# A graph network on one core: the graph transformer's attention as one pass over pairs of an edge block and a 32-node tile, and a merged opening

## The edit

`stage_scores`, `stage_softmax` and `stage_aggregate` of the transformer layer are replaced by one unrolled stage, `stage_attention`. Its unit is a pair of one 128-edge block and one 32-node tile that the block touches: 880 slots in 220 groups of four. For each group it gathers the source rows, transposes them, multiplies them with a 128 x 128 tile of U (4 heads x 32 nodes) that is loaded from DRAM by a tile number read at run time, adds a mask, takes the maximum over the edges on VectorE with a running maximum along the pairs of one tile, exponentiates on ScalarE, transposes back, and multiplies with the same gathered rows; VectorE rescales the node tile's accumulator and adds. Nothing is spilled. The list of pairs is made in earlier stages (`PairPlan` beside the first relational sum, `PairRows` with 16 gathers beside the second relational table), and the stage of the second norm now writes U to DRAM. Besides, the opening's three stages become `stage_begin`, the one-hot masks of the first attention layer and of the last sum are written by eight VectorE instructions of 128 columns instead of one of 1024, and `stage_transformer_end` transposes the small factors once instead of once a tile.

```diff
 R_REL = 8
+TW = 32
+NB = 2 * ST
+TN = -(-N // TW)
+TN4 = 4 * NT
+PC, PB = 8, 110
+PR = PC * PB
+assert NB + TN - 1 <= PR and PR % 4 == 0
+FAR, FLOOR = 2.0 ** 60, 2.0 ** 58
...
+        def stage_begin():
...
+                    dve.wait_ge(s_x, 32)
+                    ch(dve.tensor_reduce(mu, v3(X[:]), AX_X, ALU.add))
+                    ch(dve.tensor_scalar(mu, mu, 1.0 / D, None, ALU.mult))
...
+                    for a, b in GROUPS:
+                        dve.scalar_tensor_tensor(v3(H[:, a * D:b * D]), v3(H[:, a * D:b * D]), 0.0,
+                                                 bc_in(std[:, a:b], D), ALU.max, ALU.mult).then_inc(s_h, 1)
                     dve.wait_ge(s_gath, 256)
...
+                    dve.wait_ge(s_w, 48)
+                    dve.wait_ge(s_ev, 7)
+                    ch(dve.tensor_tensor(v3(srcs), tab[:, :, 0:D], bc_mid(asb, NT), ALU.mult))
+                    dve.tensor_reduce(tab[:, :, D:D + 8], srcs.rearrange("p (t h c) -> p t h c", t=NT, c=16), AX_X,
+                                      ALU.add).then_inc(s_st, 1)
...
+                    transpose_tiles(pe, H, s_h, s_t)
+                    pe.wait_ge(s_w, 48)
+                    project_tiles(pe, HT, w, s_mm, s_te)
                     pe.wait_ge(s_slot, 1)
...
-        def stage_scores(name, heads, table, width, node_tab, node_w, spill, aside=None):
...
-        def stage_softmax(name, heads):
...
-                        dve.tensor_tensor(v3(M[s % 2]), bc_mid(iota_row[:], 8), bc_in(drel[:, 8 * s:8 * s + 8], P),
-                                          ALU.is_equal).then_inc(m_done, 1)
+                        for k in range(8):
+                            ins = dve.tensor_scalar(M[s % 2][:, k * P:(k + 1) * P], iota_row[:],
+                                                    drel[:, 8 * s + k:8 * s + k + 1], None, ALU.is_equal)
+                        ins.then_inc(m_done, 1)
...
-        def stage_gat_table():
...
+                for g in range(7):
+                    n = self.width(g)
+                    self.moved(sp, 4 * g + 2)
+                    self.moved(sp, 4 * g + 3)
+                    sp.dma_start(tab_u[16 * g:16 * g + n // TW].rearrange("t f c -> f t c"),
+                                 self.u[g % 4][:, 0:4 * n].rearrange("f (t c) -> f t c", c=P)).then_inc(self.s_uo[g % 4], 16)
...
+                nc.gpsimd.memset(A[:, 0:TN4 * 129], 0.0)
...
+                pe.wait_ge(self.s_b7e, 4)
+                for g in range(7):
+                    n = self.width(g)
+                    x = HT[:, 512 * g:512 * g + n]
+                    pe.wait_ge(s_te, g + 1)
+                    for h in range(4):
+                        i = 4 * g + h
+                        if i < 7:
+                            pe.wait_ge(s_te, i + 1)
+                        else:
+                            self.moved(pe, i - 7)
+                        nc.tensor.matmul(PS[:, (i % 7) * 512:(i % 7) * 512 + n], self.m[:, h * P:(h + 1) * P], x,
+                                         start=True, stop=True).then_inc(self.s_u, 1)
+                    if g:
+                        pe.wait_ge(self.s_ce, g)
+                    nc.tensor.matmul(PS[0:4, 3584:3584 + n], self.v, x, start=True, stop=True).then_inc(self.s_c, 1)
...
+        def stage_attention():
+
+            NG, RG, RU, W = PR // 4, 12, 6, 129
+            ACC = A[:, 0:TN4 * W]
+            o = TN4 * W
+            G = A[:, o:o + RG * 4 * W]
+            o += RG * 4 * W
+            U = [A[:, o + 512 * i:o + 512 * (i + 1)] for i in range(RU)]
+            o += 512 * RU
+            DB = [A[:, o + 512 * i:o + 512 * (i + 1)] for i in range(3)]
+            MK = [A[:, o + 1536 + 512 * i:o + 2048 + 512 * i] for i in range(3)]
+            o += 3072
+            XT, PT, PB_ = ([A[:, o + 1024 * j + 512 * i:o + 1024 * j + 512 * (i + 1)] for i in range(2)] for j in range(3))
+            o += 3072
+            T = [A[:, o + 4 * W * i:o + 4 * W * (i + 1)].rearrange("p (u e) -> p u e", e=W) for i in range(2)]
+            o += 8 * W
+            nf, hot = att[:, 4096:4096 + PR], att[0:TN, 5120:5120 + PR]
...
+            with nc.Block() as block:
+                @block.sync
+                def _(sp):
+                    sp.dma_start(nf, pair_nf.rearrange("c p -> (c p)").unsqueeze(0).to_broadcast([P, PR])
+                                 ).then_inc(s_nf, 16)
+                    sp.dma_start(ct.rearrange("t (h n) -> t h n", h=4),
+                                 c_rows[:, 0:TN * TW].rearrange("h (t n) -> t h n", n=TW)).then_inc(s_ct, 16)
+                    for g in range(NG):
+                        if g >= 3:
+                            sp.wait_ge(mask_done, g - 2)
+                        sp.dma_start(DB[g % 3], rows[0:1, 512 * g:512 * (g + 1)].to_broadcast([P, 512])
+                                     ).then_inc(s_db[g % 3], 16)
+                        tiles = load_tiles(mybir.EngineType.SP, npair, 4 * g, TN - 1)
+                        if g >= RU:
+                            sp.wait_ge(score_done, g - RU + 1)
+                        for u, n in enumerate(tiles):
+                            sp.dma_start(U[g % RU][:, u * P:(u + 1) * P],
+                                         tab_u[bass.ds(n, 1), :, :].rearrange("o f c -> (o f) c")
+                                         ).then_inc(s_ut[g % RU], 16)
+
+                @block.gpsimd
+                def _(pool):
+                    for g in range(NG):
+                        if g >= RG:
+                            pool.wait_ge(sum_done, 2 * (g - RG + 1))
+                        for u in range(4):
+                            o = ((g % RG) * 4 + u) * W
+                            pool.indirect_dma_start(
+                                out=G[:, o:o + D], out_offset=None, in_=tab_x,
+                                in_offset=bass.IndirectOffsetOnAxis(ap=idx_pair[:, 4 * g + u:4 * g + u + 1], axis=0)
+                            ).then_inc(full[g % RG], 16)
...
+                    def turn(g):
+
+                        pe.wait_ge(full[g % RG], 64 * (g // RG + 1))
+                        if g >= 2:
+                            pe.wait_ge(xt_done, g - 1)
+                        for u in range(4):
+                            o, b = ((g % RG) * 4 + u) * W, (g % 2) * 512 + u * P
+                            ins = nc.tensor.transpose(PS[:, b:b + P], G[:, o:o + D], ident[:])
+                        ins.then_inc(turn_done, 1)
+
+                    def scores(g):
+
+                        pe.wait_ge(xt_done, g + 1)
+                        pe.wait_ge(s_ut[g % RU], 64 * (g // RU + 1))
+                        if g >= 2:
+                            pe.wait_ge(t_done, g - 1)
+                        for u in range(4):
+                            b = 1024 + (g % 2) * 512 + u * P
+                            ins = nc.tensor.matmul(PS[:, b:b + P], U[g % RU][:, u * P:(u + 1) * P],
+                                                   XT[g % 2][:, u * P:(u + 1) * P], start=True, stop=True)
+                        ins.then_inc(score_done, 1)
+
+                    def turn_back(g):
+
+                        pe.wait_ge(p_done, g + 1)
+                        if g >= 2:
+                            pe.wait_ge(pb_done, g - 1)
+                        for u in range(4):
+                            b = 2048 + (g % 2) * 512 + u * P
+                            ins = nc.tensor.transpose(PS[:, b:b + P], PT[g % 2][:, u * P:(u + 1) * P], ident[:])
+                        ins.then_inc(back_done, 1)
+
+                    def sums(g):
+
+                        pe.wait_ge(pb_done, g + 1)
+                        if g == 0:
+                            pe.wait_ge(s_cpe, 1)
+                            pe.wait_ge(s_one, 1)
+                        for v in range(2):
+                            if g:
+                                pe.wait_ge(acc_done, 4 * (g - 1) + 2 * v + 2)
+                            for u in (2 * v, 2 * v + 1):
+                                o, b = ((g % RG) * 4 + u) * W, 3072 + 512 * v + (u % 2) * W
+                                ins = nc.tensor.matmul(PS[:, b:b + W], PB_[g % 2][:, u * P:(u + 1) * P], G[:, o:o + W],
+                                                       start=True, stop=True)
+                            ins.then_inc(sum_done, 1)
+
+                    for i in range(NG + 3):
+                        if i < NG:
+                            turn(i)
+                        if 1 <= i <= NG:
+                            scores(i - 1)
+                        if 2 <= i <= NG + 1:
+                            turn_back(i - 2)
+                        if i >= 3:
+                            sums(i - 3)
+
+                @block.scalar
+                def _(act):
+                    def move_turned(g):
+
+                        act.wait_ge(turn_done, g + 1)
+                        if g >= 2:
+                            act.wait_ge(score_done, g - 1)
```

(179 more changed lines are left out.)

930 lines of the change are left out of this document (394 added, 536 removed).

## The computation

```python
h = jnp.maximum(_layernorm(x), 0.0)
q = (h @ Wq + bq).reshape(n, 4, 128)
k = (h @ Wk + bk).reshape(n, 4, 128)
v = (h @ Wv + bv).reshape(n, 4, 128)
alpha = einsum('ehc,ehc->eh', q[dst], k[src]) / sqrt(128)
amax = segment_max(alpha, dst)
ex = exp(alpha - amax[dst])
attn = ex / (segment_sum(ex, dst)[dst] + 1e-16)
out = segment_sum(attn[:, :, None] * v[src], dst).mean(axis=1)
```

## Baseline

| | |
|---|---|
| time, median of 3 runs | 6750.9 us (6744.51 to 6752.97) |
| the profiled execution | 6743.84 us, span 6742.1 us |
| busy: PE, PEld | 4286.5 us (64%), 3682.7 us (55%) |
| busy: VectorE, ScalarE, GpSimd | 3221.8 us (48%), 1803.9 us (27%), 4533.2 us (67%) |
| mean granted clock of TensorE | 0.716 |
| the opening's three stages, with their barriers | about the first 105 us |
| DMA | 568.44 MB, 84 GB/s on average |

### One profiled run, no edit

How to read it: one execution, slowest core, us unless ns; L and a number is a source line. 1 busy time by engine, 2 the same in 40 slices (tenths; PEclk the granted TensorE clock), 3 DMA queues, 4 the chain that set the end, 5 groups by cost and what they waited for, 6 DMA issues and landing times. The chain is left out here.

```text
span 6742.1 us, 81337 instructions
## 1 busy us (share of the span) xinstructions
PE 4286.5 (64%) x19084; PEld 3682.7 (55%) x19085; DVE 3221.8 (48%) x6829; ACT 1803.9 (27%) x5245; POOL 4533.2 (67%) x4579
## 2 busy tenths in 40 slices
PE   2677777654333367777777777775799993333334
PEld 2676666534333356666656666664688883333334
DVE  3555555632222233333346888887677773111113
ACT  1222222100000023333333445443566651000000
POOL 3777777267777737777764777774577744777772
PEclk6555555676555577777778999998899996555556
DMA  3333333142222132222213545444222211111111
GB/s 95 103 99 103 99 103 103 51 142 63 63 63 57 53 113 59 58 59 59 59 47 107 159 159 158 155 157 132 86 75 75 75 40 51 52 52 51 52 52 32
DMA packets 266372, 568.44 MB, mean 84 GB/s; under 512 B 89346, under 2 KB 138361, under 8 KB 265433
## 3 DMA queue, kind: packets, MB, share of 16 engines
q0 software_dynamic: 130688, 271.45, 15.2%
q1 hardware_dynamic: 135510, 294.82, 12.5%
HBM read 471.19 MB, written 101.55 MB: 85 GB/s over the span
## 5 line engine op out<-in xcount | busy, mean ns | idle before, releaser
L1448 PE MATMUL PS<-arena,att 128*128 x3328 | 739.1, 413 | 1226.8 <-DMA arena<-tab_h,HT 632.3
L923 PE MATMUL PS<-arena 128*128 128x258 f32 (+1 forms) x4992 | 1325.4, 433 | 254.3 <-ACT arena L881 237.4
L1448 PEld LDWEIGHTS PS<-arena,att 128*128 128x128 f32 x3328 | 687.5, 315 | 1279.9 <-issue 1279.9
L923 PEld LDWEIGHTS PS<-arena 128*128 128x128 f32 x4992 | 1087.3, 220 | 470.3 <-issue 264.4
L1089 POOL DMA_INDIRECT arena<-tab,idx_src x832 | 873.6, 1050 | 323.8 <-issue 253.2
L1397 POOL DMA_INDIRECT arena<-tab_rel,HT x782 | 754.8, 965 | 393.5 <-issue 238.0
L540 PE MATMUL PS<-arena 128*128 x3328 | 819.2, 401 | 238.0 <-DVE arena L600 229.0
L1397 POOL DMA_INDIRECT arena<-tab_h,HT x782 | 765.2, 978 | 301.1 <-issue 238.0
L401 POOL DMA_INDIRECT arena<-tab_rel,arena x832 | 790.8, 950 | 250.6 <-issue 225.6
L401 POOL DMA_INDIRECT arena<-tab_x,arena x832 | 785.9, 945 | 255.2 <-issue 251.1
L979 DVE TENSOR_TENSOR arena<-arena,PS 128x258 f32 (+2 forms) x1664 | 515.5, 353 | 812.2 <-PE PS L923 812.2
(11 more groups left out here) (331 smaller groups left out, 4509.8 us busy)
## 6 DMA issues: line engine op xcount, KB each, us to landing
arena<-drel_rows SPq DMA_DIRECT2D x208, 512.0 KB
spill<-arena SPq DMA_DIRECT2D x104, 516.0 KB, 3.0
arena<-spill SPq DMA_DIRECT2D x104, 516.0 KB
tab_rel<-arena SPq DMA_DIRECT2D x50, 512.0 KB
arena<-tab,idx_src POOLq DMA_INDIRECT x832, 2.5
arena<-tab_rel,arena POOLq DMA_INDIRECT x832
arena<-tab_x,arena POOLq DMA_INDIRECT x832
arena<-tab_rel,HT POOLq DMA_INDIRECT x782, 2.5
```

The costliest lines, as they stand in the source:

```text
L923: ins = nc.tensor.matmul(PS[:, b:b + wc], M[q % 2][:, k * P:(k + 1) * P], rhs, start=(g == 0), stop=(g == 1))
L1448: ins = nc.tensor.matmul(acc, M[s % RM][:, k * P:(k + 1) * P], G[:, bass.ds(e * (2 * D) + g * D, D)], start=False, stop=True, skip_group_c ...
```

## On the chip

Change in run time: -12.1%.

The changed kernel takes 5932.41 us (median of 8 runs, 5930.83 to 5936.22) against 6747.57 us before in the same runs: ratio 0.8793, 95% interval 0.8784 to 0.8803, 815 us less. The profiled execution's span is 5933.0 us, 809.1 us less than the one of before; GpSimd is busy for 4084.8 us of it (69%), TensorE for 3522.3, VectorE for 2555.5 and ScalarE for 1431.7. As stages are walled off by barriers, each stage's length is the distance between the first transfers that SyncE issues in it and in the next one.

A forecast was written before the change was run, and what follows sets the result against it. The new attention stage was held bound by a VectorE-TensorE ring, 1165 us against 1882. Summed, 6751 - 717 - 27 - 23 - 3 + 5 = 5986 us; likeliest 5990, range 5890 to 6130 us.

The forecast's parts named there:

- The gathers: New attention stage: 880 gathers at 1.25 us each, from the old scores stage, need 1100 us, 5.0 us a group.
- The loop at 5.2 us a group: New attention stage: VectorE 2.5 us, TensorE 2.3 us and handovers in a ring; 220 groups plus 20 us make 1165 us.
- the old three stages: Transformer's edge part before the change: scores 1056 us, softmax 100 us and aggregate 726 us, 1882 us together.
- TensorE's 2.3 us: New attention stage: TensorE's share of the 5.2 us that a group takes between VectorE's additions and its next scores.
- The strongest way to a slower time: New attention stage: matmul, ScalarE and VectorE parts run one after another, 2680 us, total about 7500 us; slower overall 0.02.
- The opening: Merged opening stage: the norm overlaps the gathers' latency, 27 us less of about 105.
- The narrow masks: First attention and last sum: masks written in 128-column pieces may give back 15 us and 8 us.
- Writing U to DRAM: Stage of the second norm, which now stores U: costs 5 us.
- The transformer's end: Stage after the transformer's edge part, small factors transposed once: gains 3 us.

## Looking back

### Why the time came out 815 us lower, and where the prediction missed

**Main cause: the new attention stage runs at the pace of its gathers, and all else that three stages did hides beside them.** The transformer's edges took 1888.8 us in three stages (scores about 1060, softmax about 100, aggregate about 730) and take 1120.8 us in one. In it GpSimd issues 880 gathers of 128 rows back to back, from 3582.84 to 4682.3 us; that is 1.25 us each, 944 ns and a gap of 0.3 us. The first two and the last two in GpSimd's timeline (start us, length us):

```profile
3582.84 0.96 POOL L1672 DMA_INDIRECT arena<-tab_x,idx_a  x1 [46.41 <-POOLq L69]
3584.10 0.95 POOL L1672 DMA_INDIRECT arena<-tab_x,idx_a  x1 [0.30 <-issue]
...
4680.11 0.94 POOL L1672 DMA_INDIRECT arena<-tab_x,idx_a  x1 [0.30 <-issue]
4681.36 0.94 POOL L1672 DMA_INDIRECT arena<-tab_x,idx_a  x1 [0.30 <-issue]
```

What follows them is 21 us in which the last groups drain. Three runs show that it is the gathers and not the loop between VectorE and TensorE. With only a quarter of the gathers the stage took 980.6 us, 4.37 us a group instead of 4.99. With all gathers and one more VectorE addition of 256 columns in each group it took 1125.6 us, 5 us more, which is what the gathers themselves grew by (836.4 us busy against 831.6); with a quarter of the gathers the same addition made it 72 us longer. The addition's own length costs nothing where the loop has slack.

It is not the transfers' bandwidth either: the gathers keep their pitch of 1.25 us whether the DMA engines are busy for 57% of the time, as here, or for 18%, as in the last sum (955 ns and the same gap). Nor does a gather become shorter when gathers are rare: with a quarter of the gathers GpSimd waited 3 to 4 us before most of them, and each still took 949 ns. What the 0.3 us in front of each gather are, no run took apart. The Trainium skill says in "Perfetto Trace Analysis", section "DMA Instruction — SWDGE (GPSIMD)", that the end which the profiler shows for such a DMA is that of writing its descriptors and not that of moving the data. This trace fits that: the 944 ns hardly change with the load on the DMA engines, and TensorE waited up to 2.4 us for the rows of gathers that GpSimd had done with.

**The gathers (right).** The prediction took 1.25 us for each from the old scores stage and got 1100 us for 880. Measured from the first to the last are 1099 us.

**The loop at 5.2 us a group (wrong, and the step that failed).** The prediction had VectorE's work, the part of TensorE's that follows it and the handovers, 2.5 + 2.3 us and 0.4 us, run in a ring that is longer than the gathers' 5.0 us and so sets the pace. The gathers set it; the ring alone takes 4.37 us. So the stage was foretold as 1165 us instead of 1121, and 44 of the 58 us between 5990 and 5932 lie here; another 7 us are the old three stages, which took 1888.8 us and not 1882. The other misses, of 8 to 15 us each, went both ways and nearly cancelled.

TensorE's 2.3 us, about ten products at 234 ns, came out near the 2.05 us measured by luck, as two errors cancelled. The first is the count: from the old last sum the prediction read 160 instructions in 37.39 us as 160 products, 234 ns each at a granted clock of 0.52, and took 16 of them for a group. But it is 80 blocks that go through in 100 us. The same stage in the changed kernel has 160 instructions of PE beside 80 gathers (POOL):

```profile
5400.00:5500.00 100.00, 36.75 (x160) 34.06 (x160) 16.97 (x80) 0.00 (x0) 75.61 (x81) 0.53 0.18 52
```

So each product stands there as two instructions, and a group of the new stage has 24 instructions, not 16. The second is the clock: it was taken as half, and the stage ran at 0.92 of full, the middle of the stage with a quarter of the gathers at 1.00. The timeline of that run shows one turn of the loop:

```profile
4001.01 0.35 DVE L1829 SCALAR_TENSOR_TENSOR arena<-PS,att,arena 128x128 f32<-128x128 f32 x1 [1.07 <-PE PS L1708]
...
4003.22 0.34 DVE L1858 SCALAR_TENSOR_TENSOR arena<-arena,att,PS 128x129 f32 x1
...
4003.61 0.71 PE L1733 MATMUL PS<-arena 128*128 128x129 f32 x4 [0.65 <-DVE arena L1858]
...
4004.16 0.60 PE L1697 MATMUL PS<-ident,arena 128*128 128x128 f32 x4
...
4004.60 1.06 PE L1708 MATMUL PS<-arena 128*128 128x128 f32 x8
...
4005.69 0.35 DVE L1829 SCALAR_TENSOR_TENSOR arena<-PS,att,arena 128x128 f32<-128x128 f32 x1 [1.06 <-PE PS L1708]
```

VectorE's logits and additions take from 4001.01 to 4003.56 us, 2.55 us; its last additions release the second half of the sums (4 instructions, 0.71 us), then come four turns (0.60 us) and four scores (8 instructions, 1.06 us), overlapping a little, 2.05 us in all for 16 instructions, and at 4005.69 us VectorE begins anew. This turn took 4.68 us and the next one 4.34.

What a turn takes at half clock, short stretches of the changed kernel show. In this one TensorE had waited 1.27 us for gathered rows, and the granted clock went from 1.00 to 0.50 (a stretch of busy time, then turns, L1693, and sums, L1729, in TensorE's timeline):

```profile
4480.00:4490.00 10.00, 8.52 (x38) 8.07 (x39) 3.41 (x14) 5.63 (x15) 7.56 (x9) 0.51 0.50 138
...
4481.02 1.11 PE L1693 MATMUL PS<-ident,arena 128*128 128x128 f32 x4 [1.27 <-DMA arena<-tab_x,idx_a]
...
4485.15 2.22 PE L1729 MATMUL PS<-arena 128*128 128x129 f32 x8 [0.46 <-DVE arena L1854]
...
4487.16 1.06 PE L1693 MATMUL PS<-ident,arena 128*128 128x128 f32 x4
```

From one group's turns to the next one's are 6.14 us, and the same 6.14 us stand at 3801.71 and at 4071.57 us, also at a granted clock of 0.50 and behind a wait for gathered rows (1.8 and 2.2 us). That is more than the gathers' 5.0 us, so the gain of this stage hangs on the clock: at 6.14 us the 220 groups would need some 1350 us (an estimate; no run held the clock down). The gathers went on at 7.56 us busy of 10 in that stretch, because twelve groups of buffers stand between them and TensorE. Such dips are short, and the slack of 0.6 us a group makes them good.

**The strongest way to a slower time (no overlap at all, 7500 us)** did not come about: TensorE, ScalarE and VectorE are busy for 809, 660 and 714 us of 1121, together twice the stage, which they can be only side by side. For a group that is 3.7, 3.0 and 3.2 us, where this rival had 3.7, 3.5 and 4.

**The opening (right in direction, too small):** foretold were 27 us less, measured are 40.2. The norm and the table's product now run while the 16 sorting gathers are under way, and the first table's second multiply moved from VectorE to GpSimd (6.9 us); no run took the two apart.

**The narrow masks (half right):** 8 us were foretold for the last sum and 15 us for the first attention. The last sum lost 17.9 us, and with the wide masks put back in the changed kernel 14.2 us of them returned, so the masks are the cause of most. In the first attention putting them back costs 8.2 us, so the narrow masks do help there too; but the stage as a whole grew by 9.5 us against the kernel before. Its gathers took 873.6 us before, 879.9 us after and 891.4 us after with the wide masks. In four executions with the narrow masks the stage took 1179.9, 1181.4, 1185.4 and 1186.5 us, so some 7 us are scatter between runs; what makes the rest is open. The changed kernel's trace points to why the narrow masks give less here than the 15 us foretold: VectorE's next instruction behind the masks is a multiply of two tensors over 1024 columns, which the change left as it was. Of the gathers between 200 and 1150 us, the 84 that overlap this multiply alone take 1.52 us on average, the 82 that overlap masks alone 1.01 us, and the 459 that overlap neither 0.96 us.

**Small terms.** Writing U to DRAM was put at 5 us more, and the stage became 4.5 us shorter: 28 products, 24 of them of 512 columns, take the place of 200 of 128 or 129 columns (TensorE is busy with them for 23 us instead of 53), and the seven stores stand beside them. The list of pairs was given no price; the first relational sum became 4.8 us longer (7.1 to 7.5 us in four further executions of the new kernel with small parts changed) and the second table 4.2 us. The transformer's end was to gain 3 us from 24 transposes fewer and lost 5.2. In the same four executions it took 105.1 to 113.1 us against 103.7 before, so the size of the loss is uncertain. A stretch of 20 us near its start, before and after at the same place in the stage:

```profile
5510.00:5520.00 10.00, 10.00 (x75) 8.85 (x74) 5.61 (x15) 3.36 (x11) 0.91 (x2) 0.95 0.00 1
5520.00:5530.00 10.00, 10.00 (x78) 8.82 (x77) 8.21 (x26) 3.44 (x10) 1.82 (x4) 1.00 0.01 2
```

```profile
4710.00:4720.00 10.00, 7.12 (x30) 6.41 (x31) 3.28 (x5) 1.76 (x3) 0.00 (x0) 0.50 0.09 20
4720.00:4730.00 10.00, 10.00 (x44) 8.76 (x44) 4.84 (x12) 1.17 (x2) 0.91 (x2) 0.53 0.01 2
```

TensorE got through 75 and 78 instructions at a granted clock of 0.95 and 1.00 before, and through 30 and 44 at 0.50 and 0.53 after, though it was busy for 7.12 and 10.00 us of each ten. The Trainium skill says in "TensorE: Matmul & The Clock Gate", section "Part 1: The HAM clock gate", that TensorE's clock is set by how busy it has been; both levels stand in these rows. The stage has its full clock later now, which may be what it lost; why the clock rose later, no run took apart.

### What to carry to other kernels

Where one engine issues gathers back to back, count them: number times pitch is the floor of the stage, and work of other stages that fits beside it is free; here two stages of 830 us together vanished, while the one with the gathers grew by 65 us, 60 of them for 48 gathers more. Before pricing an engine from a row of instructions, divide the instructions by the units of work done in that stretch, as a 4-byte product stands in this trace as two instructions and a transpose as one. To find out whether a loop or a feeder sets the pace, add a small operation to the loop twice, once with the feeder and once without most of it; only the pair of runs says both that the operation lies in the loop and that the loop has slack.

### What the runs showed of the hardware that was not expected

- A gather by GpSimd becomes longer beside certain VectorE work, and only the gathers that overlap it in time do. In the new kernel's last sum the gathers with no mask instruction beside them take 0.94 us, whichever way the masks are written. Beside a mask instruction of 1024 columns that reads two tensors they take 1.04 us, beside masks written in pieces of 128 columns from one tensor and a scalar 0.96 us, which makes the stage 14 us shorter over its 782 gathers. In the first attention the ones beside the 1024-column multiply take 1.52 us. The Trainium skill's "GPSIMD Engine Reference", section "8. Key points", says that GpSimd shares its memory interfaces with VectorE and contends there with VectorE instructions in a 2-port mode or with two inputs in SBUF. The instructions of two tensors agree with it. It is not the number of tensors alone: in the first relational sum the masks are written in pieces of 128 columns from one tensor and two scalars, and the gathers beside them take 1.04 us against 0.95. Which property decides, no run took apart.
- At full clock four products of 128 columns in 4-byte floats took 1.06 us, 265 ns each, and four transposes of the same size 0.60 us, 150 ns each. The Trainium skill's "FP8 and Floating Point Precision", section "TensorE Precision Notes", gives full fp32 four passes through the array; how the trace splits them over the two instructions no run here shows.
